# An LSTM recurrence of 512 steps: the loop over turns written out

**Trace summary.** The page is one execution under the profiler, slowest core; times in us unless marked ns, Lnnn a source line. Parts: engine busy times, 40 slices in busy tenths (PEclk is TensorE's granted clock), DMA queues, the critical chain, the costliest instruction groups (busy, mean ns, idle before and its releaser), DMA issues. The chain is left out here.

```text
span 2934.8 us, 83875 instructions
## 1 busy us (share of the span) xinstructions
PE 2723.1 (93%) x29014; PEld 2187.2 (75%) x29014; DVE 2086.0 (71%) x7112; ACT 1427.2 (49%) x4214; POOL 668.7 (23%) x981
## 2 busy tenths in 40 slices
PE   3999999979999999999999979989888988888898
PEld 3788888858888898888888866666666666666665
DVE  6667667646766666766666657777777777777777
ACT  2455455446555555555555534444444444444443
POOL 2122134412222222222222212221212222222220
PEclk7999999989999999999999966565665556556656
DMA  3434334245545555655455400000000000000000
GB/s 125 140 132 136 126 136 154 72 154 192 187 157 185 181 173 159 203 174 173 158 187 189 160 31 6 7 7 7 5 7 7 6 7 7 7 7 7 7 6 7
DMA packets 130757, 278.02 MB, mean 95 GB/s; under 512 B 18119, under 2 KB 47047, under 8 KB 124329
## 3 DMA queue, kind: packets, MB, share of 16 engines
q1 hardware_dynamic: 123848, 252.66, 26.6%
q0 software_dynamic: 3584, 14.70, 1.3%
q10 hardware_dynamic: 3008, 6.39, 0.6%
HBM read 175.12 MB, written 98.57 MB: 93 GB/s over the span
## 5 line engine op out<-in xcount | busy, mean ns | idle before, releaser
L972 POOL TENSOR_TENSOR prob<-prob,rinv 128x512 f32<-128x512 f32 x256 | 259.7, 1041 | 831.5 <-DVE rinv L1018 829.8
L1408 ACT ACTIVATE forget<-f_ps 128x16 f32<-128x16 f32 x512 | 93.8, 183 | 478.3 <-DVE f_ps L1548 478.3
L1324 PE MATMUL ffn_ps<-weh,hs 128*128 128x512 f16 x512 | 273.1, 587 | 0.0
L908 ACT ACTIVATE prob<-prob,nmax 128x512 f32<-128x512 f32 x256 | 184.4, 721 | 164.7 <-DVE nmax L1010 164.7
L1443 POOL CAST now<-share 128x128 f16<-128x128 f32 x248 | 71.8, 290 | 633.1 <-ACT share L1386 425.5
L1025 DVE COPY dist<-dist_ps 128x320 f32<-128x320 f32 x256 | 124.7, 487 | 121.4 <-PE dist_ps L728 121.4
L1257 PE MATMUL f_ps<-hs,whl 128*128 128x8 f16 x2048 | 136.7, 172 | 65.1 <-DVE hs L1559 62.3
L1559 DVE TENSOR_TENSOR hs<-out_gate,tc 128x16 f16<-128x16 f32 x512 | 89.4, 175 | 132.9 <-ACT tc L1415 131.9
L1257 PE MATMUL gi_ps<-hs,whl 128*128 128x8 f16 x4096 | 179.9, 167 | 3.8 <-issue 3.8
L1265 PE MATMUL gi_ps<-hs,whh 128*128 128x16 f16 x4096 | 182.7, 173 | 0.0
L1536 DVE SCALAR_TENSOR_TENSOR acc<-ffn_ps,pick,acc 128x128 f32<-128x128 f32 x512 | 176.3, 346 | 7.3 <-PE ffn_ps L1324 2.1
(11 more groups left out here) (229 smaller groups left out, 8552.7 us busy)
## 6 DMA issues: line engine op xcount, KB each, us to landing
skew<-dist SPq DMA_DIRECT2D x256, 320.0 KB, 2.8
prob<-skew SPq DMA_DIRECT2D x256, 256.0 KB, 2.9
raw<-in_w_dram SPq DMA_DIRECT2D x48, 1024.0 KB, 5.0
part<-context SPq DMA_DIRECT2D x34, 1024.0 KB, 5.3
context<-split POOLq DMA_DIRECT2D x8, 1024.0 KB, 5.1
x_raw<-in_xT_dram SPq DMA_DIRECT2D x8, 512.0 KB, 5.4
x<-in_xT_dram ACTq DMA_DIRECT2D x4, 1024.0 KB, 9.2
raw_w<-in_wqkvo_dram SPq DMA_DIRECT2D x4, 1024.0 KB, 7.4
```

Source lines behind the costliest of these rows:

```text
L908: act.activation(prob[:, i, :], prob[:, i, :], ACT.Exp, scale=-1.0, bias=nmax[:, i:i + 1], accum_out=total[:, i:i + 1]).then_inc(exp_done, 1)
L972: pool.tensor_tensor(prob[:, i, :], prob[:, i, :], rinv[:, i:i + 1].to_broadcast([P, L]), ALU.mult).then_inc(prob_done, 1)
L1324: mm = pe.matmul(bank[:, :], hidden(par, part, k), w[:, k, cols], start=False, stop=(n == 6))
```

**Timings so far.**

| what | value |
|---|---|
| time, median of 3 (lowest, highest) | 2936.38 us (2934.55, 2938.72) |
| the profiled execution's own time, its span | 2936.92 us, 2934.8 us |
| instructions | 83,875 |
| TensorE, matmuls | 2723.1 us busy (93% of the span) |
| VectorE, ScalarE, GpSimd | 2086.0, 1427.2, 668.7 us busy |
| recurrence, first to last tanh of the cell (line 1415) | 1705.9 to 2920.5 us |
| granted TensorE clock, mean | 0.819 |

**Computes.**

```python
x = x + attention(mixture_of_experts(x, cond))
xW = einsum('ntd,dg->ntg', x, Wx) + b
def step(carry, xw_t):
    prev_h, prev_c = carry
    a = xw_t + prev_h @ Wh                       # [8, 4 * 256]
    i, f, o = (sigmoid(a[:, n * 256:(n + 1) * 256]) for n in range(3))
    g = tanh(a[:, 768:])
    next_c = f * prev_c + i * g
    next_h = o * tanh(next_c)
    return (next_h, next_c), next_h
hs = scan(step, (cond, zeros), xW)               # 512 steps, one after the other
idx = argmax(softmax(hs @ router_w + router_b))  # one of 8 experts for each row
out = x + gate[idx] * (hs @ expert_w[idx] + expert_b[idx])
```

**Modification.** All 16 turns are written out by the program that generates the instructions. Turns 1 to 14 no longer share a loop body, there is no jump, and every semaphore count, slot and address in them is a constant. The work, its order on each engine and its buffers are as before. The store loop of SyncE stays.

```diff
@@ -1219,10 +1219,8 @@
         def turns(eng, body):
 
-            body(0, first=True)
-            with eng.Fori(1, SUBS // 2 - 1) as u:
-                body(u)
-            body(SUBS // 2 - 1, last=True)
+            for u in range(SUBS // 2):
+                body(u, first=(u == 0), last=(u == SUBS // 2 - 1))
```

**Effect.** Run time went down by 1.7%.

Written out, the kernel takes 2,888.56 us (2,887.52 to 2,890.27, 4 runs) against 2,937.55 us before in the same comparison; the ratio is 0.9829, with a 95% interval of 0.9806 to 0.9852. It is faster by 49 us, 1.7%. One of the four runs of before in this comparison took 2,949.92 us; 25 later runs of the same kernel have a median of 2,934.65 us, against which the gain is 46 us.

The account below looks back on a forecast made before the run. The recurrence was taken as a step-to-step chain no engine can run ahead of, 2.2 to 2.3 us a step. Removing 34 to 36 us of jumps and 11 us of register cost, 45.6 us together, gave 2,890 us, range 2,880 to 2,902.

Parts of the forecast that it names:

- The size: In the recurrence, 14 looped turns would fall from 1073.2 to 1027.6 us, so 45.6 us go.
- The pause ahead of the matmul: At the loop's 13 jumps back, TensorE stood idle with nothing to wait for, 44.3 us in all, not all net loss.
- The example of a jump that it gave: At one jump back, TensorE idled 4.31 us and tanh came 5.73 us after the one before, instead of about 2.3.
- The split: Of the looped turns' 45.6 us, about 34 to 36 us come from jumps and 11 us from registers.
- the registers' term: Looped turns without a jump are 0.8 us slower, with counts and addresses from registers; 11 us in all.
- That the cost is what TensorE's pause shows: In the recurrence, time in which TensorE cannot start the next step's matmuls adds to the end; 13 pauses, 44.3 us.
- That straight code could run dry by itself: In written-out turns, 28 pauses of 3.4 us, 95 us less 46 gained, would give about 2,985 us; slower had chance 0.04.
- That the clock would not change: The granted clock, 0.59 to 0.61 in looped and written-out turns alike, was expected to stay.

Follow-up runs that it names:

- the hint: The looped kernel of before with one BRANCH_PREFETCH_HINT instruction more in each pass on each of the four engines; 2,931.74 us, ratio 0.9987.

**Why the prediction was right, and where it was not.**

The main cause: the loop over 14 turns had 13 jumps back to code some 76 us behind, and each jump lengthened the chain from step to step by 2.7 us on average, in which TensorE and VectorE stood without the profile naming anything that they waited for. With the jumps taken away and the register work kept, the time from the first to the last step fell from 1,214.6 to 1,179.6 us (35.0 us); with constants in place of the registers it fell on to 1,167.8 us (11.8 us).

- The size, 45.6 us off for a time of 2,890 us: right; 2,888.56 us was measured; that is 46 us below the median of 25 runs of the kernel before (2,934.65 us), and the recurrence became shorter by 46.8 us. It came out well because it was taken from whole stretches of the same trace, looped turns (74.2 us for the one without a jump, 76.7 us on average over all 14) against 16 written-out steps with the same side work (73.4 us a turn), and not from the pause alone. The pause ahead of the matmul, 44.3 us in all, would have overstated the jumps by 9 us, since part of it covers ordinary waiting. The example of a jump that it gave, a step of 5.73 us, was one of the two longest; eleven of the 13 took 4.6 to 4.9 us. That did no harm, because the sum did not use it.
- The split, 34 to 36 us for jumps and 11 us for registers: right, with 35.0 and 11.8 us. The kernel with single-pass loops that kept its registers took 2,898.61 us, 10 us above the written-out one. There was some luck in the registers' term: its 0.8 us a turn was the difference of one turn and half a turn, while turns of the written-out kernel differ among themselves by as much (72.70, 73.10 and 73.60 us). Over 13 turns it came to 0.9 us (74.2 against 73.3). The first attempt at it, in which the loop variable could have only one value, took 2,888.88 us and had lost its registers: 79,699 instructions against 79,531.
- That the cost is what TensorE's pause shows: this step failed. The prediction told the jump as a pause of TensorE. With TensorE alone written out the kernel took 2,932.26 us, a ratio of 0.9994 (0.9983 to 1.0006), no gain clear of the noise, because VectorE then stood 2.7 us at each of its own 13 jumps. With the other three written out and TensorE looped it took 2,917.86 us, so TensorE's loop alone costs 29 us, the other three alone 44 us, and all four 46 us. The pauses overlap, so the profile before showed only the longest of them. The total came out right only because the change took all four away at once.
- That straight code could run dry by itself, the way to the other side that was named: it did not, over 512 steps. Queue 8 brought a packet about every 7 us (160 in 1,167.8 us), and the longest wait of a step's first sigmoid is 1.3 us in the whole recurrence.
- That the clock would not change: right. The granted clock of the eleven turns in the middle is 0.60 in both kernels; the three turns with a stretch of their own had 0.59 to 0.61 before and 0.57 to 0.64 after.

**What to carry to other kernels.**

Where a chain from step to step sets the time, the jump back of a long loop body can cost a pause each time: here it was 2.7 us for every 32 steps of 2.3 us. Price it from a stretch with the jump against one without it in the same trace, and not from the idle time of one engine. Take the loop from all engines of the chain: here the pauses ran side by side, so that freeing TensorE alone gained nothing clear of the noise, and freeing the other three alone 17 of 46 us. Before a run is believed that is meant to keep one part of a change, the number of instructions in its trace tells whether the part is still there.

**What the runs showed of the hardware that was not expected.**

VectorE's 16-column multiply behind a wait for a register's count was recorded with 250 ns, and with 228 ns behind a wait for a constant. The value followed VectorE's own code: it was 253 ns with only TensorE written out, 228 ns with only TensorE looped, and 223 ns in the first turn of the kernel before, which has constants. Why the register's work shows inside the instruction's recorded time was not tried.

Thirteen short jumps on each of four engines cost nothing measurable (2,885.63 against 2,888.56 us). By the trace's records VectorE's next instruction came 0.2 us after each of them. An estimate from it for the 13 jumps of one engine is 13 x 0.2 = 2.6 us, which lies within the spread of these runs (2,884.43 to 2,891.36 us).

A jump back over a whole turn can come without packets of code: with the hint, queue 14 brought no packet for 1,000 us of the loop, where it had brought 65, and VectorE went on 0.3 us after its jump. TensorE, with the longest code of a turn (some 2,670 instructions in the trace, where VectorE has 425), kept its packets on queue 8 (157 against 158) and a pause of 3.0 us against 3.4. Whether the length is the reason was not tried.
